# Last layer of a graph network: fourteen plain-row supertiles for eleven beside the storing of the table

## The edit

The last layer does 14 supertiles with plain rows in place of 11, and 82 by the table in place of 84; 106 in place of 107 are left for the matmul way. The first step computes 11 tiles of the table, not 12, and each later step 3, not 4. The loading of the wide rows of h (from which the two halves of the rows for the matmul gather are split) and the split itself become a function that is called behind the turning of the rows; they stood ahead of the first one-hot table and of the turning.

```diff
-PLAIN, LEAD, DIRECT = 11, 2, 84
+PLAIN, LEAD, DIRECT = 14, 2, 82
 SPLIT_FROM = 4
-FIRST_TILES = 12
+FIRST_TILES = 11
...
             for p in range(2):
                 far_tok = s_far.by(act.dma_start(parts[p][LAST_AT + LASTK:LAST_AT + ROWS6, GJ - 1, :], t["far"]), 16)
-            act.wait_ge(*stored)
-            s_wide.by(act.dma_start(wide[:, 0:GJ - 1, :], h_dram[0:full, :].rearrange("(j p k) f -> p j (k f)", p=P, k=KK)), 16)
...
-            return parts, fold, u_scale, [toks[-1], far_tok]
+
+            def split():
+                act.wait_ge(*stored)
+                s_wide.by(act.dma_start(wide[:, 0:GJ - 1, :], h_dram[0:full, :].rearrange("(j p k) f -> p j (k f)", p=P, k=KK)), 16)
+                tok = s_wide.by(act.dma_start(wide[LAST_AT:LAST_AT + LASTK, GJ - 1, :], h_dram[full:NP, :].rearrange("(p k) f -> p (k f)", k=KK)), 16)
+                dve.wait_ge(*tok)
+                toks = []
+                for at, js in ((slice(0, P), slice(0, GJ - 1)), (slice(LAST_AT, LAST_AT + LASTK), slice(GJ - 1, GJ))):
+                    hi, lo, src = parts[0][at, js, :], parts[1][at, js, :], wide[at, js, :]
+                    link(dve, dve.tensor_scalar(hi, src, HSCALE - 1.0, None, ALU.mult))
+                    toks.append(step(dve, dve.scalar_tensor_tensor(lo, src, HSCALE, hi, ALU.mult, ALU.subtract)))
+                return toks[-1]
+
+            return parts, fold, u_scale, far_tok, split
...
-            TILES = [0] + [FIRST_TILES + 4 * i for i in range(PLAIN - 1)] + [NT]
+            TILES = [0] + [FIRST_TILES + 3 * i for i in range(PLAIN - 1)] + [NT]
...
-            parts, fold, u_scale, part_toks = gather_plain_tables(s, stored, wide)
+            parts, fold, u_scale, far_tok, split_tables = gather_plain_tables(s, stored, wide)
             make_hot(0)
             turn_rows()
+            part_toks = [split_tables(), far_tok]
```

## What the kernel has to compute

```python
V = weight.reshape(in_dim, num_bases, out_dim)
W_rel = jnp.matmul(w_comp, V).reshape(num_rels, in_dim, out_dim)
h_src = h[src]
e = jnp.concatenate([h_src @ Ws.T, he @ Ws.T, h[dst] @ Ws.T], axis=1) @ Wa.T
msg = jnp.einsum('ei,eio->eo', h_src, W_rel[rel_type]) * e
h_out = jax.ops.segment_sum(msg, dst, num_segments=n_nodes)
```

## The kernel as it stood

| | |
|---|---|
| time before, median of 3 | 3835.04 us (3833.26 to 3835.83) |
| profiled execution, its time / its span | 3841.77 / 3837.5 us |
| last layer begins (its first loads) | 2572.6 us |
| tiles of the table stored | 2593.7 to 2708.5 us |
| 2600 to 2700 us | PE 73.9, DVE 62.9, ACT 65.1, POOL 66.9 us busy; DMA share 1.01, 380 GB/s |
| 3000 to 3200 us | PE 197.8, DVE 189.0, ACT 56.5, POOL 164.2 us busy; DMA share 0.28, 58 GB/s |
| eight fetches of a plain supertile | 0.94 us each, 0.30 us between them |

### One profiled run, no edit

How to read it: one execution, slowest core, us unless ns; L and a number is a source line. 1 busy time by engine, 2 the same in 40 slices (tenths; PEclk the granted TensorE clock), 3 DMA queues, 4 the chain that set the end, 5 groups by cost and what they waited for, 6 DMA issues and landing times. The chain is left out here.

```text
span 3837.5 us, 79575 instructions
## 1 busy us (share of the span) xinstructions
PE 3454.7 (90%) x28639; PEld 2041.5 (53%) x28788; DVE 2832.6 (74%) x6513; ACT 1352.5 (35%) x2982; POOL 2066.2 (54%) x2942
## 2 busy tenths in 40 slices
PE   6878877999999977999999999567899999999997
PEld 4656654554455543555555455343566666666665
DVE  8999993232221137888888788456899999999997
ACT  6899990001100002333333333206222222222222
POOL 1000000883000007888888888416888888888884
PEclk8999998999899979999999999778899999999998
DMA  6444437866163384222222222389422223332322
GB/s 167 65 93 64 93 63 332 308 219 264 57 251 147 147 331 90 64 60 62 64 60 63 56 58 57 122 272 365 119 56 59 55 55 60 55 57 59 55 56 47
DMA packets 471492, 453.47 MB, mean 118 GB/s; under 512 B 355445, under 2 KB 402965, under 8 KB 459959
## 3 DMA queue, kind: packets, MB, share of 16 engines
q1 hardware_dynamic: 394582, 400.92, 34.1%
q0 software_dynamic: 50096, 37.33, 6.4%
q10 hardware_dynamic: 26417, 10.05, 1.0%
HBM read 353.92 MB, written 95.85 MB: 117 GB/s over the span
## 5 line engine op out<-in xcount | busy, mean ns | idle before, releaser
L1842 POOL DMA_INDIRECT rows<-typed_table,ring x576 | 665.3, 1155 | 172.8 <-POOL pause L1844 154.0
L1422 PE MATMUL L_ps<-ring,L_T 128*128 128x448 fp8e4 (+1 forms) x4606 | 670.8, 386 | 42.3 <-DMA ring<-adj 38.8
L2265 PE MATMUL l_ps_g<-ring,h_part 128*128 128x512 f16 x2568 | 628.4, 381 | 6.1 <-DVE l_tyh L2251 6.0
L1422 PEld LDWEIGHTS L_ps<-ring,L_T 128*128 128x128 f16 (+1 forms) x4606 | 327.6, 104 | 371.1 <-issue 59.9
L2271 ACT ACTIVATE l_sel<-l_ps_g 128x512 f16<-128x512 f32 x428 | 255.5, 597 | 707.5 <-PE l_ps_g L2266 449.8
L634 PE MATMUL cells<-keys,lows 128*128 128x147 f16 (+5 forms) x2744 | 373.3, 283 | 120.4 <-DVE keys L595 104.8
L1434 DVE SCALAR_TENSOR_TENSOR L_Y<-L_ps,L_scale,dinvB 128x448 f32<-128x448 f32 x84 | 57.4, 683 | 483.2 <-PE L_ps L1422 482.9
L2233 POOL DMA_INDIRECT ring<-typed_table,l_idxA x336 | 354.3, 1055 | 95.6 <-POOL pause L2235 93.9
L1904 DVE TENSOR_TENSOR dinvB<-G,tyh 128x1024 f16<-128x1024 f16 x260 | 307.1, 1222 | 132.8 <-ACT G L1891 132.8
L2233 POOL DMA_INDIRECT l_rows<-typed_table,l_idxA x336 | 343.9, 1024 | 99.1 <-POOL pause L2235 99.1
L634 PEld LDWEIGHTS cells<-keys,lows 128*128 128x128 f16 x2744 | 287.1, 141 | 204.0 <-DVE keys L595 171.3
(11 more groups left out here) (387 smaller groups left out, 5026.5 us busy)
## 6 DMA issues: line engine op xcount, KB each, us to landing
ring<-adj SPq DMA_DIRECT2D x67, 2744.0 KB, 10.8
adj<-ring SPq DMA_DIRECT2D x14, 2744.0 KB, 9.2
typed_table<-ring SPq DMA_DIRECT2D x49, 765.0 KB, 7.6
ring_fifth<-src_div_mod_rows SPq DMA_DIRECT2D x130, 256.0 KB
l_krow<-src_div_mod_rows SPq DMA_DIRECT2D x107, 256.0 KB
l_trow<-type_row SPq DMA_DIRECT2D x118, 180.0 KB
attr<-in_he POOLq DMA_DIRECT2D x25, 512.0 KB, 5.9
klast<-last_keys SPq DMA_DIRECT2D x86, 128.0 KB
```

What stands on the lines that cost most here:

```text
L1422: ins = pe.matmul(bank[at:at + rows, 0:CH], d["T"][q][:, k, 0:rows], ring[r][:, k, :], start=n < side, stop=n >= NT - side, tile_position= ...
L1842: r_tok_[g] = r_in[b].by(pool.indirect_dma_start(rows[b][:, j, :], None, t1_dram, bass.IndirectOffsetOnAxis(ap=idxA[:, k * SUP + j:k * SUP ...
L2265: pe.matmul(ps_g[p][:, 0:HE], parts[p][:, j, :], hot[b][:, j, h * HE:(h + 1) * HE], start=j == 0, stop=False)
```

## Timing with the edit

Run time stayed within half a per cent, up by 0.41%.

| | before | after |
|---|---|---|
| time, median | 3837.2 us (22 runs) | 3853.1 us (22 runs) |
| ratio, 95% interval | | 1.0041 (1.0030 to 1.0052) |
| span of the profiled execution | 3837.5 us | 3850.5 us |

What follows compares the result with a forecast made beforehand. GpSimd's row fetches were taken to bound the plain supertiles and TensorE the rest: +22 us for the plain phase, -11.5 us of TensorE, some -2 us for gathers, so +8 us: 3843 us, range 3835 to 3850.

Steps and rivals of the forecast that it cites:

- Slower, with the plain phase longer by three supertiles and TensorE relieved behind it: Last layer: three more plain supertiles lengthen the plain phase, TensorE has less work behind it; +8 us, slower by over 0.2% 0.52.
- the sum: Whole last layer: +22 us, less 11.5 us, less some 2 us for gathers, giving +8 us.
- its second term: Behind the plain phase: one matmul and two table supertiles fewer take 9.3 + 2 x 1.1 = 11.5 us off TensorE.
- The plain phase 22 us longer: Plain supertiles: eleven fetches at 10.1 us from about 2629 end about 2740, last messages about 2749, 22 us later.
- The forecast's way to the other side: Plain phase freed earlier, steady work begun only 10 us late, TensorE 4 us ahead: about 3829 us; faster by over 0.2% 0.10.
- 2 us for gathers that TensorE would do in the slack before: In the slack before TensorE becomes the limit, it does gathers early, which saves some 2 us.
- GpSimd sets the pace of the plain phase: Beside the table's storing, GpSimd fetches rows without pause, 10.3 us a supertile; VectorE needs some 7 us and waits.
- GpSimd's table fetches, begun later and two fewer, end where they did and keep their lead: Behind the plain phase: table fetches begin 26 us later, two fewer at 12.8 us each, so their end and lead stay.

## Review

### Why the prediction was wrong in its size

The forecast was 3843 us, between 3835 and 3850, or 8 us more than the 3835.0 us of the first three runs; measured were 3853.1 us, 15.9 more than the 3837.2 us of 22 runs. The direction was right, the size was not. Below, the *plain phase* is the stretch from the layer's first load to the end of the last plain messages, in which the table is also stored.

The cause of the loss: the change gives two supertiles from the table to the matmul way, and behind the plain phase TensorE, busy 99 to 100% of the time at a granted clock of 1.00, is the limit. With only that part made (eleven plain supertiles, 82 by the table) the kernel took 1.0036 (1.0022 to 1.0050) of the time before; with the whole change but 84 by the table it took 0.9987 (0.9973 to 1.0001). The four combinations, with the layer counted from its first load and cut at the end of the last plain messages:

| plain / table / matmul | plain phase | what follows | layer |
|---|---|---|---|
| 11 / 84 / 107 (before) | 154.6 us | 1110.3 us | 1264.9 us |
| 14 / 84 / 104 | 184.7 us | 1081.6 us | 1266.2 us |
| 11 / 82 / 109 | 152.8 us | 1125.6 us | 1278.4 us |
| 14 / 82 / 106 (after) | 182.8 us | 1097.6 us | 1280.4 us |

Each row is one profile, the third of them from another chip than the second. The table adds up. Three supertiles moved from matmul to plain add 30.0 us to the first stretch and take 28.0 to 28.7 us from the second: 1.3 to 2.0 us lost in the layer. Two moved from table to matmul add 15.3 to 16.0 us to the second. Two spreads of the tiles and two places of the wide rows made no difference: with twelve tiles first and four a step the changed kernel still took 1.0041 of the time before, and the kernel before with the late wide rows alone took 1.0002.

Point by point:

- **Slower, with the plain phase longer by three supertiles and TensorE relieved behind it: right.** The mechanism of the sum held, and so did its second term: one matmul and two table supertiles fewer were to take 11.5 us off behind the plain phase, and 12.7 came off.
- **The plain phase 22 us longer: this term failed; it was 28.2 us.** The forecast let the last plain messages begin 3 us behind the last fetches and end about 2749, 176.4 us from the layer's first load; they ended at 182.8. The fetches ran at 10.2 us a supertile, not 10.1, and started 1.8 us earlier, not 3, so they ended 2.6 us later than forecast (2740.04 in a layer that itself began 2.5 us earlier). The other 4 us are the tail: from the end of the last fetch to the end of the last messages the forecast put 9 us, and it was 12.9, as it had been before (2714.31 to 2727.21). Three tiles a step thin the stores out but leave the last tile in the step of the last but one plain messages, so the 5 us wait for the last stores, which the forecast dropped, came again (4.71 us); two sets of compares and two messages follow it, and the last messages began 7.1 us behind the last fetch. Storing the tiles three steps earlier took that wait away but did not shorten the phase: the fetches then ended 3.5 us later, the last plain rows were what VectorE waited for (4.08 us), and the phase was 182.5 us. The forecast's way to the other side, a plain phase only 10 us longer and 3829 us in all, did not come.
- **2 us for gathers that TensorE would do in the slack before: not seen.** The two stretches leave 28.2 - 12.7 = 15.5 us. The forecast's terms, 22 - 11.5 - 2, make 8.5: 6.2 us were missing in the first and 2 here, and 1.2 more than forecast came off behind. Another 2.2 us of the miss lie in the time before, which was 3835.0 us in the first three runs and 3837.2 in 22.
- **GpSimd sets the pace of the plain phase: only half the story.** With half the fetches left out for the last eight of the fourteen plain supertiles the phase shrank by 10.6 us of some 40; with eleven supertiles, by 2.6 of 25, and GpSimd then waited for tiles. Nor was VectorE's wait in the kernel before chiefly one for GpSimd's rows: from the fourth plain supertile on it waited 7.2 us for them, 10.7 for the edges' types behind the stores and 4.9 for the last stores; after the change it was 25.4 us for the rows. Before, fetching and storing ended together. So there was no slack left under which another supertile's fetches could hide, and a plain supertile beyond the eleventh cost its full 10 us; a matmul one costs 9.3 to 9.6 us by the table above.
- **What the sum hid.** It put one matmul and two table supertiles into a single term of 11.5 us of relief. Parted, that is three matmul supertiles less, 28 us, and two turned from the table to matmul, 16 us back. The forecast had both prices (9.3 and 1.1 us of TensorE, so 16.4 us for the two); so parted, the exchange of the tables would have been seen as the loss, and as separable.
- **GpSimd's table fetches, begun later and two fewer, end where they did and keep their lead: only in part.** Counted from the layer's first load they began 28.2 us later but ended 11.8 us earlier, at 12.6 us a supertile for 12.8, and stood 53.8 us ahead of their use, 25.9 before. That lead was not needed: with 84 by the table it was 13.7 us, and what followed the plain phase still took 16.0 us less than with 82. Whether an 85th would be waited for was not tried.

The last fetch of a plain supertile is not the moment its rows are there. In the changed kernel with the tiles stored three steps earlier that fetch's line ended at 2748.70, and the messages that waited for its data began at 2751.96, 3.3 us later. The Trainium skill, page Perfetto Trace Analysis, section "DMA Instruction — SWDGE (GPSIMD)", says why: the profiled end of a transfer that GpSimd issues is the writing of its last descriptor, not the end of the move. This trace agrees with it.

### What to carry to other kernels

When a change moves work between several ways of doing it, price each exchange alone, on the engine that limits each stretch: a net count hides that one exchange is neutral (three plain for three matmul supertiles, +1.3 to +2.0 us) and another is the loss (two matmul for two table ones, +15 to +16 us). Here, work hidden beside a store was free only until the engine that issues it was as late as the store; past that point it cost its full price. An engine that is never idle need not be the limit (GpSimd's table fetches here): look at how far ahead of their use its results arrive.

### What was not expected of the hardware

The point at which the last layer begins differs by 16 us among the profiled executions (first load from 2559.18 to 2575.24 us), though the code ahead of it is the same. That is as large as the change's whole effect, and single times before went from 3826.9 to 3855.0 us. Part of the 16 us may be the chip, for the earliest beginning stands in a run on another one; the four experiments made on one chip differ by 11.5 us (2563.77 to 2575.24). Stretches counted from an event inside the layer agreed better: in the three profiles with eleven plain and 84 table supertiles, alike behind the plain phase, what follows the plain phase took 1110.3, 1110.0 and 1109.7 us, while their spans were 3837.5, 3829.8 and 3820.9 us. Why the beginning moves stays open.
